# A written-out order for every engine from the last scores to the first expert, and the weight splits moved

### What is the reference?

```python
x = layernorm(x + attention(x))              # 16 heads of 8, keys within 16 positions
top_v, top_i = top_k(xt @ Wg + bg, 2)        # xt: 2048 x 128
seq = cumsum(one_hot(top_i).sum(1), 0) * expert_label
valid = (seq > 0) & (seq <= 320)
flat_idx = where(valid, e * 320 + seq - 1, 8 * 320)
disp = zeros.at[flat_idx].set(xt)            # 8 experts x 320 rows x 128
h = silu(disp @ W1) * (disp @ W2)            # 128 -> 512
out = h @ W3                                 # 512 -> 128
y = (softmax(top_v) * out[flat_idx]).sum(1)
x = layernorm(x + y)
```

### What does the change do?

Groups become 4, 4, 4, 2, 2 tiles. After the last scores (step 31) the common loop ends, and each engine's program is written out line by line. The index is made on DVE: the row number is reduced straight into an integer tile and copied under a mask over a table of dump rows; POOL's five operations for it are gone. The return row travels as integer bits, and DVE's copy `ret` of it is gone; POOL scatters from `xe` itself. ACT makes 18 instead of 8 of the 24 weight thirds' high parts during attention. POOL splits 4 low parts early in attention instead of 12 after its last send, DVE 20 instead of 12 after its last `place`. WO moves one step later. SP loads six weight thirds ahead of the second half of x.

```diff
-GROUPS = [(0, 2), (2, 4), (6, 4), (10, 2), (12, 2), (14, 2)]
+GROUPS = [(0, 4), (4, 4), (8, 4), (12, 2), (14, 2)]
+LATE = 2
 SPU = 4
 LAG_K, LAG_P, LAG_O = 4, 5, 6
-STEPS = SPU * (NU + 3)
-SENDS_LAST = [0, 2, 4, 0, 2 * NT]
+STEPS = SPU * NU
 
...
-SPLIT_ACT = 8
-SPLIT_VE = 12
-SM_ROW, SM_REV, SM_TOK, SM_DUMP, SM_FLAT, SM = 0, 4, 12, 28, 60, 92
+SPLIT_ACT = 18
+SPLIT_GP = 4
+SM_ROW, SM_REV, SM_BASE, SM_TOK, SM_DUMP, SM = 0, 4, 12, 20, 36, 68
...
-            w_load(0)
+            for n in range(6):
+                w_load(n)
             x_load(2)
             x_load(3)
-            for n in range(1, 3 * E):
+            for n in range(6, 3 * E):
                 w_load(n)
-                if n % 7 == 1 and n // 7 + 1 < B:
-                    b = n // 7 + 1
+                if n % 6 == 0 and n // 6 < B:
+                    b = n // 6
...
-                    sp.wait_ge(ret_done, 2 * (e - 3))
+                    sp.wait_ge(returned[e % 2], 48 * ((e - 4) // 2 + 1))
...
-            def send_indices(i):
-
-                first, n = GROUPS[i]
-                f, v, sl, ix = flat[:, :, 0:n], valid[:, :, 0:n], slot[:, :, 0:n], index[:, :, first:first + n]
-                gp.wait_ge(slot_done, i + 1)
-                gp.tensor_tensor(f, f, sl, ALU.add).then_inc(gp_chain, 1)
-                steps[0] += 1
-                link(gp.tensor_scalar(v, sl, float(CAP), 1.0, ALU.is_le, ALU.mult))
-                link(gp.tensor_tensor(f, f, v, ALU.mult))
-                link(gp.tensor_tensor(f, f, table(SM_DUMP, i), ALU.add))
-                gp.tensor_copy(ix, f).then_inc(index_done, 1)
+            def await_group(i):
...
+                if s == SPU - 1:
+                    for n in range(SPLIT_GP):
+                        w_split_third(n)
+                if 22 <= s < 30:
+                    if s == 22:
+                        await_group(0)
+                    send_rows(0, [divmod(s - 22, 2)])
+                if s == 30:
+                    await_group(1)
+                    send_rows(1, all_rows(4)[0:2])
+
+            low_p(gp, 26)
+            send_rows(1, all_rows(4)[2:3])
+            low_p(gp, 27)
+            inverse_deviation(NU - 3)
+            for n in (28, 29, 30):
+                low_p(gp, n)
+                send_rows(1, all_rows(4)[n - 25:n - 24])
+            inverse_deviation(NU - 2)
+            send_rows(1, all_rows(4)[6:8])
+            await_group(LATE)
+            send_rows(LATE, all_rows(4)[0:4])
+            inverse_deviation(NU - 1)
+            send_rows(LATE, all_rows(4)[4:8])
+            for i in (LATE + 1, LATE + 2):
+                await_group(i)
+                send_rows(i, all_rows(2))
...
-                gp.wait_ge(ret_done, 2 * (e + 1))
                 for j in range(3):
                     n = P if j < 2 else 64
                     gp.indirect_dma_start(
-                        back, bass.IndirectOffsetOnAxis(ap=ret[0:n, e % 4, j:j + 1], axis=0),
+                        back, bass.IndirectOffsetOnAxis(ap=xe[0:n, e % 4, j, D + 1:D + 2].bitcast(I32), axis=0),
...
+            def routing_rows(i):
+
+                cols = GROUPS[i][1] * P
+                act.wait_ge(x2T_filled, i - LATE + 1)
+                act.wait_ge(spare_filled, count("LG", i - 1))
+                act.activation(x2T[:, 0:cols], s_bank[i % 2][:, 0:cols], ACT.Copy).then_inc(x2T_done, 1)
+
...
+            for n in (27, 28, 29):
+                exponents(n)
+            merged_high(NU - 2)
+            routing_rows(LATE)
+            exponents(30)
+            copy_rows(LATE)
+            gap_exponents(LATE)
+            exponents(31)
+            routing_rows(LATE + 1)
+            merged_high(NU - 1)
+            copy_rows(LATE + 1)
+            w_high(SPLIT_ACT)
+            for n in range(SPLIT_ACT + 1, 3 * E - 1):
                 w_high(n)
+            gap_exponents(LATE + 1)
+            routing_rows(LATE + 2)
+            copy_rows(LATE + 2)
+            w_high(3 * E - 1)
+            gap_exponents(LATE + 2)
...
+                link(ve.tensor_scalar(last[:, :, 0:n], pos[:, :, 0:n], -float(CAP), float((E + 1) * CAP - 1), ALU.mult, ALU.add))
...
+                ve.wait_ge(spare_filled, count("RK", i))
+                m = mb(("RK", i))
+                link(ve.tensor_tensor(seq[:, 0:n], m[:, 0:n * E].rearrange("p (t e) -> p t e", e=E),
+                                      base.unsqueeze(1).to_broadcast([P, n, E]), ALU.add))
+                ve.tensor_tensor(base, m[:, TR * E:TR * E + E], base, ALU.add).then_inc(spare_free, 1)
+                link(ve.tensor_tensor(w, seq[:, 0:n].unsqueeze(1).to_broadcast([P, 2, n, E]), pick[:, :, 0:n], ALU.mult))
+                with nc.allow_low_precision("integers below 2**24"):
+                    ve.tensor_reduce(row[:, :, 0:n], w, AX, ALU.add).then_inc(row_done, 1)
+                ve.wait_ge(row_done, i + 1)
+                link(ve.tensor_tensor(fits[:, :, 0:n], row[:, :, 0:n], last[:, :, 0:n], ALU.is_le))
+                for k in range(2):
+                    ins = ve.copy_predicated(index[:, k, first:first + n], fits[:, k, 0:n], row[:, k, 0:n])
+                ins.then_inc(index_done, 1)
...
+            maxima(31)
+            reciprocals(25)
+            unit_maxima(NU - 1)
+            normalise(25)
+            residual(NU - 3)
+            attended(26)
+            scaled(NU - 3)
+            attended(27)
+            merge_heads(NU - 2)
+            merged_low(NU - 2)
+            route_logits(LATE)
+            route_first(LATE)
+            route_second(LATE)
+            attended(28)
+            low_p(ve, 31)
+            residual(NU - 2)
+            place(LATE)
+            attended(29)
+            scaled(NU - 2)
+            attended(30)
+            attended(31)
+            merge_heads(NU - 1)
+            merged_low(NU - 1)
+            residual(NU - 1)
+            route_logits(LATE + 1)
+            scaled(NU - 1)
+            route_first(LATE + 1)
+            route_second(LATE + 1)
+            place(LATE + 1)
+            route(LATE + 2)
+            place(LATE + 2)
+
+            for n in range(SPLIT_GP, 3 * E):
...
-                if e >= 4:
-                    ve.wait_ge(returned[e % 2], 48 * ((e - 4) // 2 + 1))
-                ve.wait_ge(xe_in[e % 4], 32 * (e // 4 + 1))
-                ve.tensor_copy(ret[:, e % 4, 0:2], xe[:, e % 4, 0:2, D + 1]).then_inc(ret_done, 1)
-                ve.tensor_copy(ret[0:64, e % 4, 2:3], xe[0:64, e % 4, 2, D + 1:D + 2]).then_inc(ret_done, 1)
...
+            output(26)
+            scores_k(28)
+            scores_k(29)
+            output(27)
+            scores_k(30)
+            transpose_rows(LATE)
+            logits(LATE)
+            output(28)
+            scores_k(31)
+            out_projection(NU - 2)
+            output(29)
+            ranks(LATE)
+            output(30)
+            output(31)
+            transpose_rows(LATE + 1)
+            out_projection(NU - 1)
+            logits(LATE + 1)
+            ranks(LATE + 1)
+            transpose_rows(LATE + 2)
+            logits(LATE + 2)
+            ranks(LATE + 2)
...
-    if 0 <= u - 2 < NU and j == 2:
+    if u >= 2 and j == SPU - 1:
...
+    if s == 1:
+        return [0, 1]
+    if s % SPU == SPU - 1 and s < SPU * NU:
+        return [2 + 2 * (s // SPU), 3 + 2 * (s // SPU)]
+    return []
```

More of the change, by code:

```diff
@@ L28 @@
 I32 = mybir.dt.int32
+U32 = mybir.dt.uint32
 P = 128
@@ L128, in layer_kernel @@
     for s in range(STEPS):
-        order += [use for use in after_step(s) if use[0] in PSUM_USES]
+        order += [use for use in after_step(s) if in_spare(use)]
+    order += LAST_USES
     spare = {use: n for n, use in enumerate(order)}
@@ L150, in layer_kernel @@
         ident, small = f32c[:, 0:P], f32c[:, P:P + SM]
+        base = small[:, SM_BASE:SM_BASE + E]
+        index = small[:, SM_DUMP:SM_DUMP + 2 * NT].rearrange("p (k t) -> p k t", k=2).bitcast(I32)
         stats = sb("stats", [P, 4, 6], F32)
@@ L199, in layer_kernel @@
         seq = sb("seq", [P, TR, E], F32, actx)
[L200 to L203, removed]
+        row = sb("row", [P, 2, TR], I32, actx)
+        last = sb("last", [P, 2, TR], F32, actx)
+        fits = sb("fits", [P, 2, TR], U32, actx)
         gap = sb("gap", [P, TR], F32, actx)
@@ L494, in send_indices, with send_rows, inverse_deviation @@
                     gp.wait_ge(dram_set, 32)
+            def send_rows(i, rows_of):
+                for t, k in rows_of:
+                    send(i, t, k)
+            def inverse_deviation(u):
+                gp.wait_ge(var_done, u + 1)
+                gp.tensor_tensor(rstd[:, 0:2], vareps[:, 0:2], mhalf[:, 0:2], ALU.pow).then_inc(rstd_done, 1)
             def send(i, t, k):
@@ L513, in _, with all_rows @@
             add_bias(0)
-            to_send = []
-            for s in range(STEPS):
+            def all_rows(n):
+                return [(t, k) for t in range(n) for k in range(2)]
+            for s in range(STEPS - 1):
```

(172 more changed lines are left out.)

105 lines of the change are left out of this document (49 added, 56 removed).

### What does the profiler show before the change?

The page is one execution under the profiler, slowest core; times in us unless marked ns, Lnnn a source line. Parts: engine busy times, 40 slices in busy tenths (PEclk is TensorE's granted clock), DMA queues, the critical chain, the costliest instruction groups (busy, mean ns, idle before and its releaser), DMA issues.

```text
span 284.3 us, 5090 instructions
## 1 busy us (share of the span) xinstructions
PE 176.8 (62%) x1680; PEld 137.4 (48%) x1680; DVE 203.4 (72%) x649; ACT 127.6 (45%) x261; POOL 150.9 (53%) x203
## 2 busy tenths in 40 slices
PE   1348969779795796979665522003399999991000
PEld 1024637457563574757454411003299999980000
DVE  1336498998999989998989864843966777771382
ACT  3225665836465363746333201930146666550034
POOL 8036343633274752578345676889901453347382
PEclk9999577955559575555955555555569999996555
DMA  6368499857002590001000010113001111001744
GB/s 178 123 194 222 149 271 335 259 144 247 0 25 80 132 306 21 3 9 30 11 30 20 19 53 25 39 36 95 0 1 29 52 56 55 24 23 42 213 108 126
DMA packets 30249, 26.90 MB, mean 95 GB/s; under 512 B 2704, under 2 KB 26512, under 8 KB 30096
## 3 DMA queue, kind: packets, MB, share of 16 engines
q1 hardware_dynamic: 26160, 22.09, 26.5%
q0 software_dynamic: 1792, 3.44, 3.7%
q10 hardware_dynamic: 2272, 1.05, 1.3%
HBM read 16.84 MB, written 11.06 MB: 98 GB/s over the span
## 4 chain that ended last, share of the span: by engine, by line
DVE 32%; issue 21%; POOL 18%; PE 10%; DMA 8%; ACT 4%; SPq 3%; ACTq 1%; POOLq 0%; DVEq 0%
POOL returned L548 8%; POOL dispatched L500 7%; DVE oc L755 5%; DVE nmax L836 3%; DVE ret L900 3%; DVE vx_lo L729 2%; SPq L363 2%; DVE qx L736 2%; DMA y<-returned 2%; DVE x2a L877 2%; DVE qk_lo L722 1%; DMA qk_bias<-w_proj 1%; PE s_bank L969 1%; PE s_bank L975 1%; PE t_bank L995 1%
## 5 line engine op out<-in xcount | busy, mean ns | idle before, releaser
L320 POOL TENSOR_TENSOR p_lo<-p,p_hi 128x512 f16<-128x512 f32 x21 | 24.3, 1160 | 30.8 <-ACT p_hi L622 26.5
L548 POOL DMA_INDIRECT returned<-ye,ret x24 | 22.6, 940 | 34.1 <-DVE ye L909 28.9
L621 ACT ACTIVATE p<-t_bank 128x512 f32<-128x512 f32 x32 | 19.0, 592 | 38.3 <-PE t_bank L995 38.2
L755 DVE TENSOR_TENSOR oc<-o_bank,rden 32x64 f32<-32x64 f32 x128 | 28.0, 219 | 1.6
L990 PE MATMUL t_bank<-mT,aux 96*128 96x128 bf16 x128 | 18.2, 291 | 14.3 <-DVE mT L833 14.3
L836 DVE TENSOR_REDUCE nmax<-s_bank 128x8 f32<-128x512 f32 x32 | 21.8, 685 | 5.5 <-PE s_bank L975 5.0
L665 ACT ACTIVATE gate<-s_bank 128x320 f32<-128x320 f32 x32 | 14.0, 437 | 23.2 <-PE t_bank L1129 23.2
L919 DVE TENSOR_TENSOR h<-gate,t_bank 128x320 f32<-128x320 f32 x32 | 15.4, 483 | 12.6 <-ACT gate L665 12.6
L465 POOL TENSOR_SCALAR qx<-q,f32c 96x512 f16<-96x512 f16 x24 | 16.8, 707 | 12.7 <-DMA q<-qk_parts 12.5
L969 PE MATMUL s_bank<-half 32*128 32x512 bf16 x32 | 16.8, 525 | 9.7 <-DMA k<-qk_parts 7.6
L1012 PE MATMUL o_bank<-vx_hi,p_hi 128*128 128x66 f16 x128 | 21.5, 232 | 1.4 <-DVE p_lo L320 1.1
(11 more groups left out here) (153 smaller groups left out, 607.8 us busy)
## 6 DMA issues: line engine op xcount, KB each, us to landing
w_raw<-W SPq DMA_DIRECT2D x24, 256.0 KB, 5.3
qk_parts<-qk_hi SPq DMA_DIRECT2D x8, 256.0 KB, 2.2
returned<-zero SPq DMA_DIRECT2D x1, 2048.0 KB, 13.8
y<-returned SPq DMA_DIRECT2D x8, 256.0 KB, 4.5
q<-qk_parts SPq DMA_DIRECT2D x12, 128.0 KB, 2.8
k<-qk_parts SPq DMA_DIRECT2D x12, 128.0 KB, 2.9
dispatched<-c_disp SPq DMA_DIRECT2D x1, 1300.0 KB, 7.7
xe<-dispatched SPq DMA_DIRECT2D x8, 130.0 KB, 2.2
```

Source lines behind the costliest of these rows:

```text
L320: engine.tensor_tensor(p_lo[:, n % 2, :], p32[:, n % 2, :], p_hi[:, n % 2, :], ALU.subtract).then_inc(p_lo_done[n % 2], 1)
L548: gp.indirect_dma_start(back, bass.IndirectOffsetOnAxis(ap=ret[0:n, e % 4, j:j + 1], axis=0), ye[0:n, e % 2, j, :], None).then_inc(returne ...
L755: ins = ve.tensor_tensor(oc[lanes, u % 2, first:second + 1:second - first], num, rden[lanes, n % 2].unsqueeze(3).to_broadcast([QB, 2, NG, ...
```

### How long did it take before?

| what | value |
|---|---|
| median of three runs | 288.17 us |
| profiled execution, its time and its span | 286.11 us, 284.3 us |
| busy share PE, DVE, ACT, POOL | 62%, 72%, 45%, 53% |
| last maxima of scores, DVE | from 137.78 us |
| first expert's low part of the rows, DVE | from 196.71 us |
| first scatter of results, POOL | from 218.66 us |

### Did it help?

New time over old: 1.0037, so close to no change.

The changed kernel takes 288.91 us (median of 20 runs, 286.79 to 290.78), the kernel before 288.10 us (median of 20 runs); the ratio is 1.0037, with a 95% interval of 1.002 to 1.0054. It is not faster, and by a hair slower; the forecast of 274.5 us and its range of 268 to 280 us are missed.

The account below looks back on a forecast made before the run. The prediction took waits between POOL and DVE, not one engine's work, to bound the kernel where the change acts. Earlier first rows (8.5 us) plus the removed copy (5 us) gave 13.5 us less: 274.5 us, range 268 to 280.

Parts of the forecast that it names:

- the experts and the end stay as they are: After the first expert's rows are ready: the experts' stage and the kernel's end were forecast to take unchanged time.
- the removed copy: Before the experts: dropping DVE's 8.86 us copy of return rows, taken as held by POOL's weight splits, gives 5 us.
- attention's last scores: Attention: ten more high parts on ACT and four early POOL splits may cost 1 us; later WO may return it.
- The first rows: Start of the experts: the first expert's rows are split at 188.5 us instead of 197, a gain of 8.5 us.
- the tail: After attention: last index at about 175.5 us, then four sends of 1.26 us and 0.5 us of start, ending at 181.
- the last split: DVE beside the sends: 20 splits at 0.61 us each, 12.3 us, until about 188 us, narrowly deciding over the sends' 187.
- The prediction's rival: Attention and tail: waits in every step and slowed DVE splits eat the gain, ending at 291 us; chance of slower 0.03.
- Its first half: Attention: splits moved into it and the strict order make every step wait, some 0.5 us in each of 32.
- Its second half: Tail: DVE's 20 splits run at POOL's pace of 1.23 us each while sends go on.

### Why was the prediction wrong?

**The main cause of the measured outcome: the gain was there and was given back where nothing was forecast.** The scatter of an expert's results now takes its row numbers from the buffer of the expert's input rows, so the next load into this buffer waits for the scatter to land. In the changed kernel this load held PE up twice, at 222.8 and at 239.1 us, and the scatters of results took 50.5 us from the first to the last instead of 43.0. With DVE's small copy of the row numbers put back, and nothing else, they took 43.0 us again and the kernel 281.16 us instead of 288.91. This one dependency costs 7.7 us and turns a gain of 2.2% into a loss of 0.4%. (It is the kernel's own wait that costs; whether the row numbers are needed until the scatter has landed was not tried.)

**The step that failed first.** The prediction said that "the experts and the end stay as they are" once the rows are there. It counted the removed copy only as work that DVE no longer does. The copy was also what set the buffer free early: with it, a load waits for DVE's reads; without it, for three scatters of 1.26 us each on POOL and the 2.1 us until the last has landed. With the load of 2.2 us behind it, that is more than the four buffers allow. The diff shows it in one line (SP waits on `returned` in place of `ret_done`), and the durations stood in the trace of the kernel before.

**The step that failed second.** The prediction took attention's last scores to be where they were, within 1 us. Here lies most of the miss that the copy put back leaves, 281.2 us against 274.5 forecast. They are 9.5 us later in the traces shown: the maxima of these scores (step 31) start at 147.28 us instead of 137.78. Over all traces they start between 143.3 and 147.3 us in the changed kernel and its variants, and at 139.03 in the kernel before with other weight splits, so 4 to 9.5 us is the size of it. The first rows were to be ready for the experts at 188.5 us; it was 199.3. Of these 10.8 us this delay is 9.5; the tail behind it took 3.3 us longer than forecast, and the last split did not hold the rows up, for which 2 us had been counted. The delay arises late: in both traces the maxima of step 18 start at 83.50 us. The windows from there to the last maxima, first of the kernel before:

```profile
83.50:137.78 54.28, 45.03 (x531) 33.11 (x528) 50.70 (x161) 29.14 (x53) 31.97 (x42) 0.62 0.27 80
```

Then of the changed kernel:

```profile
83.50:147.28 63.78, 49.92 (x565) 37.38 (x565) 55.38 (x190) 33.72 (x63) 32.88 (x33) 0.58 0.19 57
```

DVE (third) is busy for 4.7 us more and idle for 4.8 us more. The largest change in a single operation is x2a, the write of the layer norm's rows, which runs beside POOL's p_lo (low parts of the exponentials) and is stretched by it. DVE's groups of instructions in the same two windows (count | busy us, mean ns | idle before), first of the kernel before:

```profile
L877 DVE TENSOR_SCALAR x2a<-res,mv,rstd 128x128 f32<-128x128 f32 x6 | 2.1, 391 | 0.1
L771 DVE SCALAR_TENSOR_TENSOR at_lo<-at,w_proj_sb,at_hi 128x256 f16<-128x256 f32 x4 | 3.4, 852 | 0.0
L736 DVE TENSOR_SCALAR qx<-q,f32c 96x512 f16<-96x512 f16 x6 | 3.8, 627 | 0.1
```

Then of the changed kernel:

```profile
L819 DVE TENSOR_SCALAR x2a<-res,mv,rstd 128x128 f32<-128x128 f32 x6 | 5.7, 985 | 0.1
L801 DVE SCALAR_TENSOR_TENSOR at_lo<-at,w_proj_sb,at_hi 128x256 f16<-128x256 f32 x4 | 1.9, 475 | 0.0
L766 DVE TENSOR_SCALAR qx<-q,f32c 96x512 f16<-96x512 f16 x6 | 2.0, 337 | 1.8 <-PE t_bank L1092 1.8
```

x2a takes 3.6 us more, but at_lo and qx take 3.3 us less, so the three nearly cancel. That agrees with two runs: with x2a back at its old length, by the output projection in its old step or by another step for POOL's p_lo (both with the copy put back), the last maxima came only 1.6 and 2.4 us earlier, and the kernel took 280.5 and 280.1 us where the copy alone gave 281.2. The late start in step 1, where ACT waits 3.08 us for weights, is not the cause either: without it the kernel took 288.92 us. What DVE does more is routing. In this stretch the kernel before routes one group of four tiles and the changed kernel two, which is 28 of DVE's 29 further instructions and takes 9.3 us instead of 5.0; PE also waits 3.79 us in one place, at 86.59 us, before the transposes of the first group. A run with the groups alone put back was not made, so that routing is the cause is not shown, and most of the delay stays open.

**What was right.** The prediction took DVE's copy of the return rows, 8.86 us for 256 numbers, to be held by POOL's weight splits, and it was: with all splits on DVE and the rest of the kernel before untouched, the copy took 0.16 us and the kernel 282.27 us instead of 288.27. In the changed kernel the stretch from the low part of the first rows to the first scatter is 16.2 us instead of 22.0; 5 us were forecast, 5.8 us came. The Trainium skill, on the page "SBUF — State Buffer", under "Who interferes with whom", says that VectorE and GpSimd share a pair of ports to SBUF as an exclusive lock, that casts can take it, and that the one that comes second blocks until the other's instruction is done. The trace agrees on the blocking and goes further: the copy waited not for one POOL instruction but for a run of about seven (8.86 us at 1.23 us each), until 205.9 us, when the last of them ended.

**The tail was right in kind and too large.** From the start of the last maxima to the end of POOL's last send of rows it was 53.4 us before; forecast were 43 us (137.8 to 181), and it is 46.5. DVE's 20 splits took 12.29 us for 12.3 forecast, and DVE no longer waits 4.40 us for POOL's rstd, the layer norm's scale, behind eight sends (now 0.29 us). But 16 sends stand behind the indices of the third group, which were ready only at 169.2 us, and POOL needs 1.26 us for each of them; the forecast had only the last four sends behind the last index.

**The sum.** In the traces, after minus before: last maxima 9.5, from there to the last send's end -6.9, landing to first rows -0.1, first rows to first scatter -5.8, first to last scatter 7.5, end 0.1; together 4.4 us. The prediction had 0 for the first, -10 for the second, 2 for the third (DVE's splits as the last to end), -5 for the fourth and 0 for the fifth.

The prediction's rival had every step of attention wait some 0.5 us and DVE's splits slowed to 1.23 us each, 291 us in all. Its first half names part of what came, 9.5 us by the last maxima, but they arise in the last 13 of the 32 steps and not in each. Its second half did not come: DVE's splits ran at 0.61 us each beside the sends. That its 291 us lies near the measured 288.9 is chance, for it counts no wait among the experts.

### What carries over to other kernels?

A small copy that only moves an index may be what frees a large buffer: before removing it, write down what every reuse of that buffer then waits for, and put the landing time of the new reader against the number of buffers. When a small operation shows a duration that its size cannot explain, look for what ends at the same moment on another engine; moving that neighbour (here one constant) can be worth more than removing the operation. And forecast a rewritten stretch from the time at which it begins in the new kernel, not in the old one.

### What did the runs show of the hardware?

A run of POOL instructions on SBUF held one DVE cast of 256 numbers for 8.86 us, through the end of that run; alone it takes 0.16 us. The same happens in small during attention: DVE's x2a (128x128) takes 0.87 us on average when POOL's p_lo runs beside it, and 0.35 to 0.39 us in the orders in which it does not.

A short wait of PE cost more than its length. In the changed kernel PE stood still for 1.92 us before the transposes of expert 4's rows at 222.8; the granted clock was 1.00 in the window before it, 0.59 from 222.8 to 227.0 (most of that at 1.2 GHz) and 1.00 (2.4 GHz) after it. A matmul on `s_bank` took 0.27 us there instead of 0.15. So 1.92 us of waiting became a delay of 3.7 us in the scatters behind it (9.9 us from one expert to the next instead of 6.23). The windows view of the changed kernel:

```profile
215.00:222.50 7.50, 5.89 (x40) 5.60 (x39) 5.77 (x15) 4.33 (x12) 3.64 (x4) 1.00 0.18 46
222.80:227.00 4.20, 4.20 (x17) 3.96 (x18) 0.39 (x1) 0.86 (x3) 1.86 (x2) 0.59 0.14 39
227.00:234.00 7.00, 7.00 (x49) 6.76 (x48) 5.09 (x14) 4.11 (x11) 1.92 (x2) 1.00 0.14 34
```
